# A two-layer attention kernel on eight cores: loads in long rows, a null-key product on TensorE, one rounded max row, a new order

## Chip, cores and metric

The kernel runs on the 8 cores of one Trainium2 chip. Each core works alone on two of the sixteen sequences (B = 2, T = 512 tokens, D = 128 features, fp32). The metric is the device time of the slowest core in microseconds, as median of several runs.

## What is computed

Two layers over x; each is an attention gated by a feed-forward branch. In layer 0 (16 heads of 64) one K is shared by all heads and is also V, and a learned null key stands ahead of it. In layer 1 (16 heads of 8) each head has its own Q, K and V.

```python
xn = layernorm(x)
q = (xn @ Wq) split into 16 heads, times 64 ** -0.5
kv = concat([null_kv, xn @ Wkv])                # K and V at once
s = softmax(causal(q @ kv.T)) @ kv @ Wout
g = silu(silu(xn @ wg.T) * (xn @ wu.T) @ wd.T)  # weights int32 / 127
x = x + s * g
xn = layernorm(x)
s = softmax(causal(q1 @ k1.T)) @ v1 @ W_proj + b_proj   # 16 heads of 8
g = silu(((relu(s0[..., None] * W1 + b1) * W2).sum(-1) + b2) @ Wout1 + bout)   # s0 = xn @ Win + bin
x = x + s * g
```

## The kernel before

A step has a name, a sequence and one or more of the eight PSUM banks: `sm.0.3.1@0:54` is step sm of layer 0, pair 3, part 1, of sequence 0, in banks 5 and 4. One list, `ORDER` (L107), names all steps of both sequences. Each engine walks through it and does its own part of each step, so the list sets the order on TensorE, VectorE, ScalarE, GpSimd and SyncE alike; semaphores per bank (`filled`, `drained`) and some others hold the parts together. Sequence 1 of layer 0 is laid over the end of sequence 0, and its end over layer 1 of sequence 0.

The steps of layer 0, for one sequence:

- `ln`, `nx`: VectorE takes mean and variance (L771 to L779), GpSimd raises the variance to -0.5 (`rstd`, L462), VectorE normalizes the four 128-token blocks (L786).
- `xt`: TensorE transposes them (L1010); ScalarE copies the result twice (`xf`, and `x_lead` rounded to fp32r), VectorE makes the remainder `x_rest` (L792).
- `cut.0` to `cut.3`: weights are split into a rounded part and a remainder (L724, L725) for products of three fast matmuls; `cut.0` is Wq, `cut.1` the feed-forward weights, `cut.3` those of layer 1.
- `kv`: K (L1017), copied by ScalarE, remainder by VectorE (`k_rest`, L799, L800). `vs`: V and, for all 16 heads, the score of the null key (`s_null`, L1034, L807, L808). The null key's columns come from `cut.2`: GpSimd multiplies Wq by the null row (`by_null`, L506) and VectorE sums it (L744).
- `prep0.p`: Q of a head pair (L1045 to L1050), remainder by VectorE (L816), rows moved by SyncE (L402 to L404).
- `sm`: scores with queries on partitions (L1079). VectorE masks them and takes the row maximum, with s_null as starting value (L852). `max`: GpSimd forms s_null minus maximum. `mt`: the maxima of four heads are transposed (L1106), copied by ScalarE as a rounded part, VectorE makes their remainder (L864), and SyncE puts both as rows into `q_max` (L423, four copies; layer 1 L425, two).
- `st`: scores again with keys on partitions, now less the maximum through the extra rows (L1122, L1123); ScalarE takes exp (L635), GpSimd masks and adds (L473, L487).
- `av0`, `den`, `denc`, `lt`, `rt`, `norm`, `out0`: product with V (L1176), denominators (L1192), transposes (L1206, L1213) around VectorE's reciprocals (L892 to L903), scaling (L1220, L909), output projection (L1230).
- `gate`, `up`, `down`: the feed-forward branch (L985 to L987, L1160). `warm.n`: n matmuls of 512 columns with no use for the result (L1025).

Layer 1 has the same pattern over four groups of four heads. SyncE's and ScalarE's queues start with all the loads (L384 to L390 and L543 to L547); ScalarE's activation table load (L550) stands behind its five issues.

## Time and profile before

| | us |
|---|---|
| median of 3 runs | 318.42 (318.19 to 319.25) |
| profiled execution | 320.6 |
| its span (slowest core, 0) | 318.9 |
| spans of all cores | 313.1 to 318.9 |
| TensorE, VectorE, ScalarE, GpSimd busy | 281.1, 214.1, 181.6, 100.7 |
| mean granted clock of TensorE, core 0 and core 5 | 0.936, 0.951 |

The page's busy tenths show in which fortieth of the span (8 us) an engine works; the chain of waits is read from the start, each piece being what the next one waited for. The clock row is what the throttle granted, 1.00 being 2.4 GHz; the duration of a known matmul shows which of the two levels it really had.

### The profile page before, as it was taken

How to read it: one execution, taken by the hardware profiler on the slowest of the kernel's cores; microseconds unless marked ns; L12 is line 12 of the kernel's file. 1: busy time of each engine (PE TensorE's matmuls, PEld its weight loads, DVE VectorE, ACT ScalarE, POOL GpSimd, SP SyncE). 2: the span in 40 equal slices, each digit the busy share in tenths (PEclk: the TensorE clock that was granted, in tenths of full speed). 3: DMA queues.
4: the chain of work that ended last, by engine and by line, in shares of the span. 5: the costliest groups of instructions: out<-in, count | busy, mean ns of one | idle time of the engine just before them, and what ended most of it. 6: DMA issues, size and time to landing. Idle time of an engine off the chain costs nothing.

```text
span 318.9 us, 5848 instructions; the slowest of 8 cores (313.1 to 318.9 us)
## 1 busy us (share of the span) xinstructions
PE 281.1 (88%) x1966; PEld 180.1 (56%) x1966; DVE 214.1 (67%) x740; ACT 181.6 (57%) x363; POOL 100.7 (32%) x146
## 2 busy tenths in 40 slices
PE   0079999899999799999999999998987989888983
PEld 0046685666765478857565656784743443435463
DVE  0569899778303898789577747598478697783054
ACT  1027579575766334466766594715766563658840
POOL 1430058395949100484929392002000000000000
PEclk9999999999999969999999999999798766795998
DMA  6916372231022022022220000000000000000002
GB/s 142 301 48 163 105 198 69 69 95 40 2 68 66 0 70 68 0 76 62 70 66 2 2 5 0 2 2 2 3 3 0 2 2 3 0 6 1 4 0 68
DMA packets 10717, 15.04 MB, mean 47 GB/s; under 512 B 1344, under 2 KB 5696, under 8 KB 10688
## 3 DMA queue, kind: packets, MB, share of 16 engines
q1 hardware_dynamic: 9072, 12.39, 13.7%
q10 hardware_dynamic: 1616, 2.28, 2.6%
q8 instruction: 16, 0.26, 0.3%
q14 instruction: 13, 0.11, 0.1%
HBM read 5.49 MB, written 0.52 MB: 19 GB/s over the span
## 4 chain that ended last, share of the span: by engine, by line
PE 68%; DVE 18%; issue 6%; ACT 4%; DMA 3%; POOL 1%; DVEq 0%; ACTq 0%; POOLq 0%
PE bank L1176 9%; PE bank L1122 7%; DVE bank L852 7%; PE bank L1123 6%; PE bank L1280 4%; PE bank L1079 4%; PE bank L1230 4%; PE bank L1094 3%; DMA x_b<-x_dram 3%; PE bank L1138 2%; PE bank L985 2%; PE bank L1025 2%; PE bank L986 2%; PE bank L987 2%; ACT probs L648 2%
## 5 line engine op out<-in xcount | busy, mean ns | idle before, releaser
L852 DVE CUSTOM_DVE_ANT_0 bank<-bank,res,s_null 128x128 f32<-128x128 f32 (+3 forms) x128 | 62.6, 555 | 6.0 <-PE bank L1079 5.4
L852 DVE CUSTOM_DVE_ANT_0 bank<-bank,res 128x512 f32<-128x512 f32 (+3 forms) x128 | 58.5, 525 | 10.9 <-PE bank L1094 9.9
L635 ACT ACTIVATE probs<-bank 128x384 f32<-128x384 f32 (+1 forms) x96 | 44.8, 532 | 20.5 <-PE bank L1123 20.0
L648 ACT ACTIVATE probs<-bank 128x384 f32<-128x384 f32 (+1 forms) x96 | 42.3, 542 | 8.2 <-PE bank L1138 7.9
L1122 PE MATMUL bank<-q_two,k_lead 128*128 128x256 f32 (+2 forms) x128 | 42.1, 345 | 0.4 <-DVE rowmax L852 0.3
L473 POOL TENSOR_SCALAR_AFFINE_SELECT probs<-probs 128x256 f32<-128x256 f32 x64 | 24.2, 407 | 48.6 <-ACT probs L635 48.5
L1123 PE MATMUL bank<-q_max,k_rest 128*128 128x256 f32 (+2 forms) x128 | 39.0, 323 | 0.0
L1176 PE MATMUL bank<-probs,v 128*64 128x512 f32 (+3 forms) x256 | 38.1, 439 | 0.0
L487 POOL TENSOR_TENSOR key_sum<-key_sum,probs 128x512 f32<-128x512 f32 (+1 forms) x32 | 33.4, 1043 | 2.5
L487 POOL TENSOR_TENSOR key_sum<-probs 128x768 f32<-128x768 f32 x16 | 29.3, 1832 | 1.7
L1122 PEld LDWEIGHTS bank<-q_two,k_lead 128*128 128x128 f32 x128 | 24.0, 188 | 8.7 <-issue 5.3
L541 ACT ACTIVATE o<-bank 128x512 f32<-128x512 f32 x24 | 14.3, 597 | 25.1 <-PE bank L1176 12.6
L1176 PEld LDWEIGHTS bank<-probs,v 128*64 128x64 f32 x256 | 16.2, 136 | 21.7 <-issue 19.3
L852 DVE DVE_READ_ACCUMULATOR2_ANT rowmax<- 128x1 f32 x192 | 27.1, 141 | 0.0
L1123 PEld LDWEIGHTS bank<-q_max,k_rest 128*128 128x128 f32 x128 | 24.2, 189 | 1.1
L1079 PE MATMUL bank<-k_lead,q_max 64*128 64x256 f32 (+2 forms) x128 | 20.8, 378 | 2.0 <-DVE rowmax L852 1.2
L541 ACT ACTIVATE q_two<-q_max 64x512 fp32r<-64x512 f32 x32 | 20.1, 630 | 0.7
L691 ACT ACTIVATE o<-bank,res 128x512 f32<-128x512 f32 x16 | 12.2, 778 | 12.5 <-PE bank L1249 12.5
L1079 PEld LDWEIGHTS bank<-k_lead,q_max 64*128 64x128 f32 x128 | 11.0, 186 | 12.5 <-issue 7.1
L1010 PE MATMUL bank<-res,xn_b 128*128 128x128 f32 x16 | 2.9, 313 | 17.1 <-DVE xn_b L786 17.0
L1230 PE MATMUL bank<-wout,o 128*128 128x128 f32 x128 | 17.9, 279 | 0.0
L1230 PEld LDWEIGHTS bank<-wout,o 128*128 128x128 f32 x128 | 16.2, 191 | 1.6 <-issue 0.8
(178 smaller groups left out, 484.8 us busy)
## 6 DMA issues: line engine op xcount, KB each, us to landing
q_two<-q_rest SPq DMA_DIRECT2D x32, 128.0 KB, 2.4
q_max<-q_max SPq DMA_DIRECT2D x16, 256.0 KB, 2.4
probs<-stg_dram SPq DMA_DIRECT2D x4, 512.0 KB, 5.2
res<-res_dram ACTq DMA_DIRECT2D x1, 576.0 KB, 7.2
x_b<-x_dram SPq DMA_DIRECT2D x2, 256.0 KB, 11.6
probs<-stg_dram ACTq DMA_DIRECT2D x1, 512.0 KB, 13.9
wout<-wout_dram ACTq DMA_DIRECT2D x1, 512.0 KB, 16.1
q_max<-max_t SPq DMA_DIRECT2D x32, 4.0 KB
```

The source lines that it names most:

```text
L473: last = nc.gpsimd.affine_select(pr[:, j], pr[:, j], [[0, 2], [1, P]], ALU.is_ge, 0.0, base=0, channel_multiplier=-1)
L487: nc.gpsimd.tensor_tensor(total[:, :, 384 - wide:384], (pr[:, :, P:T] if n == 0 else total[:, :, 384 - wide:384]), pr[:, :, at:at + wide], ...
L541: return nc.scalar.activation(out, in_, ACT.Copy)
L635: nc.scalar.activation(probs0[:, h % GH, a:b], ps[:, 0:b - a], ACT.Exp, scale=float(D0) ** -0.5).then_inc(drained(stp), 1)
L648: nc.scalar.activation(probs1[i][:, j, a:b], ps[:, 0:b - a], ACT.Exp, scale=float(D1) ** -0.5).then_inc(drained(name), 1)
L852: last = v.tensor_tensor_reduce(ps[:, at:at + w], ps[:, at:at + w], R("maskq")[:, T - w:T], 1.0, s_null[:, h, qb:qb + 1] if layer == 0 els ...
L1079: last = mm(bank(name)[:, at:at + w], q_max[rows, slot(2 * p), P * qb:P * qb + P], k_lead[rows, 0:w], start=True, stop=True)
L1122: mm(ps[:, o], k_lead[:, ks], queries(q_two[:, slot(h)], qs), start=True, stop=False)
L1123: last = mm(ps[:, o], k_rest[:, h % 2, ks], queries(q_max[:, slot(h)], qs), start=False, stop=True)
L1176: last = mm(ps[D0 * c:D0 * c + D0, P * kb:T], v0[:, kb, :], pr, start=kb == 0, stop=kb == 2, skip_group_check=True)
L1230: last = mm(ps[:, c], o0[:, p, c], wout[:, p, :], start=p == 0 and n == 0, stop=False, skip_group_check=True)
L1280: last = mm(ps[32 * j:32 * j + 32, P * kb:T], v1[i][:, kb, at:at + 32], pr, start=kb == 0, stop=kb == 2, skip_group_check=True)
```

## The change

- **Layouts.** x, the output, wout and wd lie in memory so that each partition's data is one row: x and the output in rows of 2 KB instead of four of 512 B. The result is turned back on the host.
- **Loads.** Wq comes in two loads (256 and 768 columns), the resident block in two (identity first). A transposed Wq (512 KB) is loaded as well; the null row is not. ScalarE issues seven loads, SyncE seven.
- **Null-key product.** The GpSimd product, VectorE's sum and `cut.2` go. A step `qn` multiplies transposed Wq by the null key's selection on TensorE (8 matmuls of 16 columns) and ScalarE copies 16 columns.
- **Wq's split** is done for the first two pairs in `cut.0`, for the rest in `cut.4`.
- **Filler.** `heat.12` and `heat.3` are 15 matmuls of 512 columns over a buffer that GpSimd sets to zero, ahead of and behind the first transposes. The 24 `warm` matmuls become 3, late in layer 1.
- **Max row.** The row maximum of layer 0 starts at a constant; a VectorE operation in step `max` takes the larger of it and s_null and rounds it (`top0`). One rounded row is transposed, copied and moved, and `k_rest` has one row of -1 instead of two. VectorE's part of `mt` goes; SyncE issues 2 copies instead of 4 per group, in layer 1 one instead of two.
- **Order and banks** are new throughout.

```diff
-    ln.0@0 nx.0@0 cut.0@0 xt.0@0:6 warm.3.0@0:1 cut.2@0 kv@0:4 vs@0:6 prep0.0@0:1 sm.0.0.0@0:24 prep0.1@0:5
...
+    ln.0@0 heat.12.0@0:1 nx.0@0 xt.0@0:3 heat.3.1@0:4 cut.0@0 kv@0:3 prep0.0@0:4 cut.4@0 sm.0.0.0@0:63 prep0.1@0:1
+    qn@0:0 sm.0.0.1@0:27 sm.0.1.0@0:04 sm.0.1.1@0:72 sm.0.0.2@0:15 cut.1@0 sm.0.1.2@0:03 null@0:6 vs@0:5 max.0.0@0
...
+        max_t0 = sb("max_t0", [GH * NB, 2, P], F32R)
+        top0 = sb("top0", [P, 2 * GH, NB], F32R)
...
-            ov = out_d.rearrange("b (n p) d -> b p n d", p=P)
-            sp.dma_start(x[0][:], xv[0]).then_inc(x_loaded[0], 16)
-            sp.dma_start(stage[:, 0:1024], stg_d[:, 0:1024]).then_inc(wq_loaded, 16)
+            sp.dma_start(x[0][:], x_d[0]).then_inc(x_loaded[0], 16)
+            sp.dma_start(stage[:, 0:2 * P], stg_d[:, 0:2 * P]).then_inc(wq_loaded[0], 16)
+            sp.dma_start(stage[:, 2 * P:1024], stg_d[:, 2 * P:1024]).then_inc(wq_loaded[1], 16)
             sp.dma_start(stage_i[:, 0:HID], wg_d).then_inc(ffn_loaded, 16)
             sp.dma_start(stage_i[:, HID:2 * HID], wu_d).then_inc(ffn_loaded, 16)
-            sp.dma_start(stage_i[:, 2 * HID:3 * HID].rearrange("p (c n) -> p c n", c=NHID),
-                         wd_d.rearrange("(c p) n -> p c n", p=P)).then_inc(ffn_loaded, 16)
...
-                    for c in range(2):
-                        src = (max_t0[:, g % 2] if layer == 0 else max_t1[i][:, g % tops1[i]])[:, c, :].bitcast(F32)
-                        if layer == 0:
-                            for odd in range(2):
-                                r, top = slot(GH * g + odd), (0 if odd else D0) + c
-                                sp.dma_start(q_max[top:top + 1, r:r + 2, :].bitcast(F32), src[8 * odd:8 * odd + 8]).then_inc(q_rows[i][g], 16)
-                        else:
-                            sp.dma_start(q1_st[i][24 + c:P:32, g % groups1[i], :].bitcast(F32), src).then_inc(q1_rows[i][g], 16)
+                    if layer == 0:
+                        for odd in range(2):
+                            r, row = slot(GH * g + odd), (0 if odd else D0)
+                            sp.dma_start(q_max[row:row + 1, r:r + 2, :].bitcast(F32),
+                                         max_t0[8 * odd:8 * odd + 8, g % 2, :].bitcast(F32)).then_inc(q_rows[i][g], 16)
+                    else:
+                        sp.dma_start(q1_st[i][24:P:32, g % groups1[i], :].bitcast(F32),
+                                     max_t1[i][:, g % tops1[i], :].bitcast(F32)).then_inc(q1_rows[i][g], 16)
                 elif kind == "proj":
...
+            nc.gpsimd.memset(wgu_rest[:].bitcast(F32), 0.0).then_inc(idle_made, 1)
             nc.gpsimd.memset(half_neg[:], -0.5).then_inc(setup_g, 1)
             nc.gpsimd.memset(k_rest[:].bitcast(F32), 0.0).then_inc(setup_g, 1)
+            pool.wait_ge(setup_g, 2)
+            nc.gpsimd.memset(k_rest[D0:D0 + 1, 0, :].bitcast(F32), -1.0).then_inc(setup_g, 1)
+            pool.wait_ge(setup_g, 3)
+            nc.gpsimd.memset(k_rest[0:1, 1, :].bitcast(F32), -1.0).then_inc(setup_g, 1)
...
-
-                        pool.wait_ge(wq_loaded, 16)
-                        pool.wait_ge(null_row_loaded, 16)
-                        nc.gpsimd.tensor_tensor(by_null, stg("wq").rearrange("p (h d) -> p h d", h=H),
-                                                null_row.unsqueeze(1).broadcast_to([P, H, D0]), ALU.mult).then_inc(by_null_made, 1)
-                        pool.wait_ge(by_null_made, 1)
-                        constants()
+                elif kind == "cut" and stp[1] == 4:
+                    constants()
...
 
-            nc.scalar.dma_start(res[:, 0:RES0], res_d[:, 0:RES0]).then_inc(res0_loaded, 16)
-            nc.scalar.dma_start(rows_in, st2_d).then_inc(null_row_loaded, 16)
+            nc.scalar.dma_start(res[:, 0:P], res_d[:, 0:P]).then_inc(ident_loaded, 16)
+            nc.scalar.dma_start(res[:, P:RES0], res_d[:, P:RES0]).then_inc(res0_loaded, 16)
+            nc.scalar.dma_start(stage[:, 1024:2048], stg_d[:, 1024:2048]).then_inc(nullsel_loaded, 16)
+            nc.scalar.dma_start(wq_turned, stg_d[:, 5120:6144].rearrange("p (c n) -> p c n", c=H // 2)).then_inc(wqt_loaded, 16)
+            nc.scalar.dma_start(rows_in, st2_d).then_inc(rows_loaded, 16)
+            nc.scalar.dma_start(wout[:], wout_d).then_inc(wout_loaded, 16)
             nc.scalar.dma_start(res[:, RES0:NRES], res_d[:, RES0:NRES]).then_inc(late_loaded, 16)
-            nc.scalar.dma_start(stage[:, 1024:2048], stg_d[:, 1024:2048]).then_inc(null_loaded, 16)
-            nc.scalar.dma_start(wout[:], wout_d.rearrange("(c p) n -> p c n", p=P)).then_inc(null_loaded, 16)
...
+                        copy(max_t1[i][:, g % tops1[i], :], ps[0:GH * NB, 0:P]).then_inc(drained(stp), 1)
                     else:
-                        copy(max_t0[:, g % 2, 0, :], ps[0:GH * NB, 0:P]).then_inc(top0_made, 1)
+                        copy(max_t0[:, g % 2, :], ps[0:GH * NB, 0:P]).then_inc(drained(stp), 1)
 
...
-            def cut_queries():
-
-                dve.wait_ge(wq_loaded, 16)
-                cut_weights(wq_lead[:].rearrange("p h n -> p (h n)"), wq_rest[:].rearrange("p h n -> p (h n)"), stg("wq"))
+            def cut_queries(pairs):
+
+                cols = slice(P * pairs.start, P * pairs.stop)
+                dve.wait_ge(wq_loaded[pairs.start > 0], 16)
+                cut_weights(wq_lead[:, pairs].rearrange("p h n -> p (h n)"), wq_rest[:, pairs].rearrange("p h n -> p (h n)"), stg("wq")[:, cols])
                 dve.sem_inc(wq_cut, 1)
...
-
...
-                                dve.wait_ge(p_arg_made, count(j, p_arg_made, old + 1))
-                        if layer == 0 and g == 0:
-                            dve.wait_ge(drained("vs"), after(i, "vs"))
...
+                        dve.wait_ge(drained("vs"), after(i, "vs"))
+                    old, j = (g - 2, i) if g >= 2 else (g + 2, i - 1)
+                    if j >= 0:
+                        dve.wait_ge(p_arg_made, count(j, p_arg_made, old + 1))
+                        dve.wait_ge(flow.filled(j, "mt", 0, old), nth(j, "mt", 0, old))
+                    own = s_null[:, GH * g:GH * g + GH, :].rearrange("p (b a) n -> p b a n", a=2)
+                    found = rowmax0[:, GH * (g % 2):GH * (g % 2) + GH, :].rearrange("p (a b) n -> p b a n", a=2)
+                    top = top0[:, GH * (g % 2):GH * (g % 2) + GH, :].rearrange("p (a b) n -> p b a n", a=2)
+                    v.tensor_tensor(top, own, found, ALU.max).then_inc(top_made, 1)
                 elif kind == "gate":
                     dve.wait_ge(th_made[0], count(i, th_made[0], stp[1] + 1))
...
+            def turned_null_product():
+
+                bank, filled, drained = flow.at(0)
+                pe.wait_ge(nullsel_loaded, 16)
+                pe.wait_ge(wqt_loaded, 16)
+                pe.wait_ge(drained("qn"), nth(0, "qn"))
+                for p in range(H // 2):
+                    at = P * p + 2 * H
+                    last = mm(bank("qn")[:, 0:H], wq_turned[:, p, :], stg("nullsel")[:, at:at + H], start=p == 0, stop=p == H // 2 - 1)
+                last.then_inc(filled("qn"), 1)
...
-                if kind == "xt":
+                if kind == "heat":
+
+                    pe.wait_ge(idle_made, 1)
+                    pe.wait_ge(drained(stp), nth(i, stp))
+                    for _ in range(stp[1]):
+                        last = mm(bank(stp)[:], wgu_rest[:, 0, 0], wgu_rest[:].rearrange("p a c n -> p (a c n)")[:, 0:T], start=True, stop=True)
+                    last.then_inc(heated, 1)
+                elif kind == "xt":
...
-                    tops = (rowmax0, rowmax1[i])[layer][:, GH * (g % deep):GH * (g % deep) + GH, :].rearrange("p h n -> p (h n)")
+                    tops = (top0[:].bitcast(F32), rowmax1[i])[layer][:, GH * (g % deep):GH * (g % deep) + GH, :].rearrange("p h n -> p (h n)")
...
-        "st2": np.ascontiguousarray(np.concatenate([rows(L0_attn_null_kv), bp_two, np.ones((P, P), f)], axis=1)),
+        "st2": np.ascontiguousarray(np.concatenate([bp_two, np.ones((P, P), f)], axis=1)),
         "wu": np.ascontiguousarray(a(L0_ffn_w_up).T),
```

TensorE, start of the program, before. `bank<-res,xn_b` are the transposes of x, `wq_lead` alone is filler:

```order
L1010 MATMUL bank<-res,xn_b 128x128 x4
L1025 MATMUL bank<-wq_lead 128x512 x3
L1017 MATMUL bank<-xf_b,res 128x512
L1034 MATMUL bank<-res,xf_b 128x80 x4
L1045 MATMUL bank<-x_lead_b,wq_lead 128x512
L1046 MATMUL bank<-x_lead_b,wq_rest 128x512
L1050 MATMUL bank<-x_rest_b,wq_lead 128x512
L1079 MATMUL bank<-k_lead,q_max 128x512 x2
```

The same place now; `probs 128x16` is the null-key product:

```order
L1024 MATMUL bank<-wgu_rest 128x512 x12
L1033 MATMUL bank<-res,xn_b 128x128 x4
L1024 MATMUL bank<-wgu_rest 128x512 x3
L1042 MATMUL bank<-xf_b,res 128x512
L1073 MATMUL bank<-x_lead_b,wq_lead 128x512
L1074 MATMUL bank<-x_lead_b,wq_rest 128x512
L1078 MATMUL bank<-x_rest_b,wq_lead 128x512
L1107 MATMUL bank<-k_lead,q_max 128x512 x2
...
L984 MATMUL bank<-probs 128x16 x8
```

Filler stands ahead of the transposes, and V with s_null (L1034) has left this place.

VectorE, start of the program, before (the rows L852 are the first row maxima):

```order
L786 TENSOR_SCALAR xn_b<-x_b,mv,rstd 128x128 x4
L724 CAST wq_lead<-probs 128x1024
L725 TENSOR_TENSOR wq_rest<-probs,wq_lead 128x1024
L792 TENSOR_TENSOR x_rest_b<-bank,x_lead_b 128x512
L744 TENSOR_REDUCE res<-probs 128x16
L799 TENSOR_TENSOR k_rest<-bank,k_lead 64x512
L800 TENSOR_TENSOR k_rest<-bank,k_lead 64x512
L807 COPY v<-bank 128x256
L808 COPY s_null<-bank 128x4x16
L816 TENSOR_TENSOR q_rest<-bank,q_max 128x512
L852 ISA bank,rowmax<-bank,res,s_null 128x512
```

The same place now:

```order
L787 TENSOR_SCALAR xn_b<-x_b,mv,rstd 128x128 x4
L793 TENSOR_TENSOR x_rest_b<-bank,x_lead_b 128x512
L723 CAST wq_lead<-probs 128x256
L724 TENSOR_TENSOR wq_rest<-probs,wq_lead 128x256
L800 TENSOR_TENSOR k_rest<-bank,k_lead 64x512
L801 TENSOR_TENSOR k_rest<-bank,k_lead 64x512
L817 TENSOR_TENSOR q_rest<-bank,q_max 128x512
L723 CAST wq_lead<-probs 128x768
L724 TENSOR_TENSOR wq_rest<-probs,wq_lead 128x768
L852 ISA bank,rowmax<-bank,res 128x512
```

Three quarters of the split of Wq stand behind the first Q and ahead of the first maximum; the copies of V and s_null have moved behind the first two pairs' maxima.

TensorE, from the last V product of sequence 0 to the transposed denominators, before:

```order
L1176 MATMUL bank<-probs,v 64x384 x2
L1176 MATMUL bank<-probs,v 64x256 x2
L1034 MATMUL bank<-res,xf_b 128x80 x4
L1079 MATMUL bank<-k_lead,q_max 128x512 x2
L1079 MATMUL bank<-k_lead,q_max 128x256 x2
L1079 MATMUL bank<-k_lead,q_max 128x384 x2
L1192 MATMUL bank<-probs,res 32x128 x4
L1192 MATMUL bank<-key_sum,res 32x384 x4
L1079 MATMUL bank<-k_lead,q_max 128x512 x2
L1206 MATMUL bank<-res,den_s 128x128 x4
```

The same place now:

```order
L1206 MATMUL bank<-probs,v 64x128 x2
L1107 MATMUL bank<-k_lead,q_max 128x512 x2
L1107 MATMUL bank<-k_lead,q_max 128x256 x2
L1107 MATMUL bank<-k_lead,q_max 128x384 x2
L1206 MATMUL bank<-probs,v 64x384 x2
L1206 MATMUL bank<-probs,v 64x256 x2
L1107 MATMUL bank<-k_lead,q_max 128x256 x2
L1107 MATMUL bank<-k_lead,q_max 128x512 x2
L1222 MATMUL bank<-probs,res 32x128 x4
L1222 MATMUL bank<-key_sum,res 32x384 x4
L1062 MATMUL bank<-res,xf_b 128x80 x4
L1236 MATMUL bank<-res,den_s 128x128 x4
```

The next sequence's first scores have moved ahead of the end of the last V product and ahead of the denominator; V with s_null (now L1062) has moved behind it.

## Rows read from the trace of the kernel before

**Rows 1.** The page: busy time of the span, busy tenths of VectorE, granted clock in 40 slices:

```profile
PE 281.1 (88%) x1966; PEld 180.1 (56%) x1966; DVE 214.1 (67%) x740; ACT 181.6 (57%) x363; POOL 100.7 (32%) x146
...
DVE  0569899778303898789577747598478697783054
...
PEclk9999999999999969999999999999798766795998
```

**Rows 2.** The chain of waits: start us, us, what; first 25 us of core 0:

```profile
0.81 9.72 DMA x_b<-x_dram
...
13.35 3.54 DVE xn_b L786 x4
...
18.80 1.65 PE bank L1025 x3
...
20.44 1.72 PE bank L1017 x2
...
23.59 0.70 DVE k_rest L800
...
24.62 0.50 PE bank L1079 x2
```

**Rows 3.** The timeline: GpSimd and VectorE at two normalizations; start us, us, engine, line:

```profile
13.28 2.34 POOL L506 TENSOR_TENSOR probs<-probs,o 128x1024 f32<-128x1024 f32 x1
...
220.28 0.66 POOL L513 MEMSET key_sum<- 128x668 f32 x1
...
220.36 1.22 DVE L786 TENSOR_SCALAR xn_b<-x_b,mv,rstd 128x128 f32<-128x128 f32 x4 [0.59 <-POOL rstd L462]
```

**Rows 4.** Lines of core 0: xcount, ns min/median/max, first and last start us:

```profile
L786 DVE TENSOR_SCALAR xn_b<-x_b,mv,rstd x1: 2353/2353/2353, 13.3 to 13.3; 128x128 f32<-128x128 f32 x1
...
L1010 PE MATMUL bank<-res,xn_b x16: 271/273/446, 17.0 to 222.9; 128*128 128x128 f32 x16
...
L1017 PE MATMUL bank<-xf_b,res x4: 592/824/1061, 20.2 to 98.1; 128*128 128x512 f32 x4
```

**Rows 5.** The same view of the transposes on core 7:

```profile
L1010 PE MATMUL bank<-res,xn_b x16: 271/272/444, 14.4 to 220.4; 128*128 128x128 f32 x16
```

**Rows 6.** Busy time by stretch, core 0: PE, PEld, DVE, ACT, POOL, clock, DMA, GB/s:

```profile
0.00:5.00 5.00, 0.00 (x0) 0.00 (x0) 0.00 (x0) 0.00 (x0) 1.19 (x6) 1.00 0.51 105
...
108.00:112.00 4.00, 2.14 (x12) 1.28 (x11) 3.67 (x17) 1.86 (x3) 0.00 (x0) 0.89 0.00 0
...
112.00:116.00 4.00, 3.85 (x10) 2.55 (x9) 4.00 (x19) 1.09 (x2) 0.36 (x2) 0.50 0.46 135
...
260.00:264.00 4.00, 3.85 (x21) 1.86 (x21) 3.53 (x11) 2.55 (x7) 0.00 (x0) 0.50 0.03 6
```

**Rows 7.** DMA issues by line: KB each, median us from issue to landing:

```profile
res<-res_dram ACTq DMA_DIRECT2D x1, 576.0 KB, 7.2
...
out<-x_b SPq DMA_DIRECT2D x2, 256.0 KB, 2.3
```

**Rows 8.** Groups by line and shape: busy us, mean ns, idle before; the row maxima:

```profile
L852 DVE CUSTOM_DVE_ANT_0 bank<-bank,res,s_null 128x512 f32<-128x512 f32 x32 | 22.7, 755 | 1.0 <-PE bank L1079 0.7 <-DVE s_null L808 0.3
...
L852 DVE CUSTOM_DVE_ANT_0 bank<-bank,res 128x512 f32<-128x512 f32 x32 | 21.1, 721 | 3.1 <-PE bank L1094 2.2 <-issue 0.8
```

**Rows 9.** The timeline: issues, ScalarE's table load, the split of wq, the wait for vs:

```profile
6.17 1.06 SPq L390 DMA_DIRECT2D x_b<-x_dram  x1
...
6.18 1.28 ACT L550 ACT_TABLE_LOAD   x1 [6.18 <-issue]
...
16.52 0.90 DVE L724 CAST wq_lead<-probs 128x1024 fp32r<-128x1024 f32 x1
...
17.46 1.23 DVE L725 TENSOR_TENSOR wq_rest<-probs,wq_lead 128x1024 fp32r<-128x1024 f32 x1
...
36.13 2.87 SPq L423 DMA_DIRECT2D q_max<-max_t  x4
...
104.40 0.42 DVE L807 COPY v<-bank 128x256 f32<-128x256 f32 x1 [2.58 <-PE bank L1034]
```

233 lines of the change are left out of this document (120 added, 113 removed).

## Prediction, made before the changed kernel was run

> **What bounds the kernel now.** I read the page's busy line and clock row first [rows 1]. The reader should see that TensorE is busy for 281.1 of 318.9 us, that nothing runs on it for the first seventeen, that VectorE's row is full between 25 and 40 us and nearly empty around 90, and that the granted clock is full for the first hundred microseconds, dips near 110 and is ragged in the last third. Next comes the chain of waits at the start [rows 2]. Until 24.62 us it is one serial line: x lands at 10.5, statistics and 1/std, four normalizations, four transposes, three filler matmuls, the K projection, the cut of K, the first scores. No engine is full there, so each microsecond taken out of this line starts everything else a microsecond earlier.
>
> Does that arrive at the end? Two cores answer [rows 4, 5]. Core 0 transposes its first x at 17.0 and its last at 222.9 us, 205.9 apart; core 7 at 14.4 and 220.4, 206.0 apart. Core 7 began 2.6 us earlier (its x landed earlier) and kept it all for 200 us. Between those marks the kernel is a belt of fixed length behind a start of varying length. I therefore carry a gain at the start at its full value.
>
> Two more places matter. Around 104 us the first sequence's attention ends and the second's begins. VectorE idles 2.58 us before 104.40 for the product that gives s_null, TensorE then waits 1.9 us out of four, and the clock of the next four is 0.50 [rows 6, 9]. In the last third the same pattern returns, for example at 260 to 264 [rows 6].
>
> **The change, term by term** (gains in us, against the profiled execution).
>
> (1) x in long rows, residents in two loads. Now x (256 KB, 512 packets of 512 B) takes 9.72 us [rows 2], while the 576 KB that ScalarE issues at the same moment take 7.2 [rows 7]. So x is not last for its bytes: it shares the DMA engines with longer rows and gets the smaller turn. After, it has 128 rows of 2 KB and beside it 64 KB of identity, then rows of 4 KB. Upper bound on its landing: 0.8 + 7.2 = 8.0, the time of the larger neighbour now, gain 2.5. Lower bound: 0.8 + 2.3 = 3.1, a 256 KB transfer that has the engines to itself, as the output does [rows 7], gain 7.4. By bytes, two heads of queue served alike need 2 x 256 KB moved, and 5 us at 105 GB/s is 0.525 MB [rows 6]: x lands near 5.0. I take 5.5, nearer to the middle of the range, since the byte count is measured in this very stretch.
>
> The Trainium skill ("DMA: Bandwidth & Descriptors", Specifications) puts the smallest transfer for line rate at 512 B; x's rows have exactly that, so by the page longer rows bring no rate of their own. The output's 512 B rows, 256 KB in 2.3 us, agree with it; x's 9.72 beside a longer neighbour speak against it. By the page's rule alone the sum would be the first rival's 313.2.
>
> (2) The null-key product leaves GpSimd. The first of four normalizations takes 2.353 us [rows 4], as long as GpSimd's product over wq beside it, 13.28 to 15.6 [rows 3]; in layer 1 all four together take 1.22, with a GpSimd memset started just ahead [rows 3]. After the change GpSimd does memsets at this point, as in that row. 3.54 - 1.22 = 2.3; if a memset of that row's length (0.66) blocked as the product did, 1.6.
>
> (3) Filler and clock. The granted clock reads 1.00 here, but the durations show TensorE at its lower level (1.2 GHz) after 17 idle us: a transpose takes 446 ns against 271 later, the K projection 1061 against 592 [rows 4]. With 12 fillers ahead of the transposes (they wait only for GpSimd's first memset and the engine has nothing else) these should run at 2.4 GHz: half of the K projection's 1.72 is 0.9, the four transposes, 0.175 shorter each and partly overlapped, 0.4. Now three fillers start at 18.80 and the K projection follows on their end at 20.44; after, three stand right behind the transposes and wait for nothing, so they end under ScalarE's copies: 0.4. Sum 1.7, from 0 (the engine cools again between fillers and xn) to 1.9. The 12 fillers cost 12 x 0.55 (the 1.65 for three) = 6.6 us from about 2: done near 8.6. xn begins 2.8 us after x lands [rows 2] and takes 1.2, so it is ready near 9.0 and nothing is added.
>
> (4) wq cut in two. The first quarter hides under the K projection. The other three quarters now stand on VectorE ahead of the first row maxima: 3/4 of (0.90 + 1.23) [rows 9] = 1.6 lost, where before the whole cut lay under transposes and copies. VectorE is full from there to the first maximum, so I charge it whole; bounds 0.8 to 1.8. The reduction L744 that goes lay in an idle wait: 0.
>
> (5) Row maxima without s_null as operand: 755 against 721 ns [rows 8]. 0.034 for each of the 16 operations up to the first maximum is 0.5, less one small `top` operation, taken as 0.2: 0.3. Later in layer 0 VectorE is not last, 0.
>
> (6) One rounded max row. The first group's four copies hold SP 2.87 us [rows 9]; two are left, 1.4 gained, and a VectorE hop between ScalarE's copy and SP goes as well. The first transposed scores wait for these rows. Bounds 0 (TensorE has other work) to 1.7; I take 1.4. Behind them on SP's queue stand the row copies of prep0.2 and later, which go out earlier too: cover only, 0.
>
> (7) Order. gate.1 now comes behind the first transposed scores: three matmuls of 512 columns, 1.65 / 2 = 0.8 lost. The 21 later fillers that disappear stood mostly between 26 and 40 us, where VectorE is full [rows 1]; they are the slack that pays for the 8 small null-key matmuls (their weights are the last load but three; they wait behind the first scores, not ahead of them).
>
> Start: 5.5 + 2.3 + 1.7 - 1.6 + 0.3 + 1.4 - 0.8 = 8.8.
>
> (8) The turn at 104 us. Because the maxima no longer need s_null, `vs` moves behind the denominator, two score steps move in front of the last half of av0.7, and four instead of two stand ahead of the denominator. VectorE's 2.58 idle us can be filled. Full effect 2.6, and if TensorE's idle then stays short, the half-clock stretch of 4 us (2.0) goes too. Bounds 0 and 4.6. The chain of denominator, transpose, reciprocal and transpose stays and will leave some idle time: I take 2.5.
>
> (9) Layer 1 and the tail: eight VectorE hops and eight small copies fewer on paths that have other work, output in rows of 2 KB: 0.5 in all. The new order and banks may give or take more, see the rivals.
>
> Sum 8.8 + 2.5 + 0.5 = 11.8: the profiled execution's 320.6 becomes 308.8. The median of the runs, 318.42, lies 2.2 below that execution. If the 2.2 was x landing late on core 0 (2.6 us later than on core 7), the change removes it and 308.8 stands; if it was anything else, 306.6. I take the middle, **307.7 us**.
>
> **Rivals.**
> A: the loads share the memory by bytes and x lands no sooner; term 1 is 0. For it: all first loads start together and nothing is removed from them. Against it: 576 KB came before 256 KB. 307.7 + 5.5 = 313.2. Chance 0.12.
> B: ScalarE is late. It issues seven loads instead of five, and its table load follows the last issue, now at 6.18 [rows 9]. SP's sixth issue takes 1.06 [rows 9]; two more like it put the table's end at 6.2 + 2.1 + 1.3 = 9.6, and at twice the price each at 11.7, while the first copy of x is wanted near 10 (xn near 9.0, then the transposes). Up to 1.7 us lost, 309.4; together with a filler that does not keep the clock (the change does not do what it says), term 3 to 0, 311.1. Chance 0.15.
> C, the other sign: the new order leaves TensorE waiting longer in layer 1, and the clock follows. The price is read at 260 to 264: four microseconds at 0.50 cost 2.0. To eat 10.7 us the order must add five or six such stretches to the half dozen there, which it does as soon as waits for ScalarE and VectorE leave TensorE idle as at 108 to 112. For it: ScalarE and VectorE carry that part and every bank was reassigned. Against it: work there only shrinks. 318.4 + 2.6 = 321. Chance 0.05.
> D: the turn gives all of its 4.6 and layer 1 loses two of its half-clock stretches (4.0) through the shorter max path: 307.7 - 2.1 - 4.0 = 301.6. Chance 0.15.
> The forecast itself, 303.5 to 311: 0.53.
>
> **How the numbers follow.** Added bounds of the terms (low ends 2.5, 1.6, 0) pull up to 6 us toward slower, term 1 and 8 at their high ends 4 us the other way. The range 300.5 to 314.5 takes in A, B and D and leaves out C and the far ends of A and D, together about 0.2. A measurement of this kernel can tell about 0.3% (1 us) from no change. Faster 0.92: everything but C and a mixture of A with a bad layer 1; same 0.03; slower 0.05.
>
> **What would show it.** x's landing at 4 to 6.5 us (1); four normalizations in 1.2 us (2); K projection near 0.9 us (3); first scores near 15 us, the first transposed scores 8 to 9 us sooner than now (4 to 7); no half-clock stretch after the turn, shorter waits of TensorE there (8); distance between the marks of rows 4 some 3 us under 206, and less than 1 us of change from there to the end (9). The prediction is wrong if x still lands after 8 us, if ScalarE's table load ends after 10, or if the clock row of the last third has more low digits than now.

## The result and the profile after

The changed kernel takes 320.82 us (median of 13 runs, 319.3 to 321.73) beside 318.77 for the kernel before on the same chip. The ratio is 1.0057 with a 95% interval of 1.0037 to 1.0078: 0.6% slower, where 3.4% faster was forecast. The profiled execution took 319.33 us, its slowest core 317.6.

The page of the changed kernel, to be laid beside [rows 1]:

```profile
PE 288.1 (91%) x1976; PEld 182.6 (57%) x1976; DVE 206.3 (65%) x733; ACT 182.3 (57%) x364; POOL 96.0 (30%) x138
...
PEclk9657999999999999999999999999789798989998
```

TensorE is busy 7 us longer: 15 early fillers and eight null-key matmuls came, 21 late fillers went, and part of the start runs at half its clock. The clock row has a new hole in its second to fourth place, between 8 and 32 us, and has lost the one at the turn (a 6 between 112 and 120 us before).

The start on core 6, TensorE's and VectorE's timeline (start us, us, engine, line; in brackets the idle time and what ended it), which answers to [rows 2 and 4]:

```profile
4.64 0.87 DVE L765 BATCH_NORM_STATS2 stats<-x_b 128x6 f32<-128x128 f32 x4 [4.64 <-DMA x_b<-x_dram]
...
7.45 1.80 DVE L787 TENSOR_SCALAR xn_b<-x_b,mv,rstd 128x128 f32<-128x128 f32 x4 [1.20 <-POOL rstd L462]
...
11.97 2.04 PE L1042 MATMUL bank<-xf_b,res 128*128 128x512 f32 x2 [1.29 <-DVE x_rest_b L793]
...
16.20 0.80 PE L1107 MATMUL bank<-k_lead,q_max 64*128 64x512 f32 x2 [0.91 <-DVE k_rest L801]
...
18.38 3.43 PE L984 MATMUL bank<-probs 128*128 128x16 f32 x16
...
22.82 0.57 DVE L852 CUSTOM_DVE_ANT_0 bank<-bank,res 128x384 f32<-128x384 f32 x1 [2.20 <-PE bank L1107]
...
24.52 1.33 PE L1107 MATMUL bank<-k_lead,q_max 64*128 64x256 f32 x8 [1.46 <-DVE rowmax L852]
```

On the slowest cores, 6 now and 0 before, x lands at 4.64 instead of 10.53, and the first scores start at 16.20 instead of 24.62. As medians of the eight cores these are 4.0 instead of 8.6, and 15.2 instead of 22.8: the first scores come near 15 us, as forecast, and 7.6 us sooner. Then the gain melts. From the first scores to the transpose of the first maximum the kernel before takes 10.2 us on every core, the changed one 12.3 to 14.8, so 3.6 us are left. The eight narrow null-key matmuls hold TensorE 3.43 us on this core (1.96 to 3.43 on the eight), VectorE waits 2.20 for what stands behind them, and TensorE waits 1.46 in return. Busy time by stretch on the same core (PE, PEld, DVE, ACT, POOL, clock, DMA, GB/s) shows the clock of it:

```profile
8.00:10.00 2.00, 0.65 (x5) 0.68 (x6) 1.25 (x4) 0.00 (x0) 0.84 (x3) 1.00 1.01 293
10.00:12.00 2.00, 0.70 (x4) 0.26 (x3) 0.86 (x2) 1.08 (x2) 0.00 (x0) 0.73 1.01 270
14.00:16.00 2.00, 1.30 (x4) 0.48 (x2) 1.23 (x2) 1.23 (x3) 0.00 (x0) 0.50 0.93 308
20.00:22.00 2.00, 2.00 (x11) 1.96 (x12) 0.62 (x3) 0.61 (x2) 0.00 (x0) 0.50 0.95 290
22.00:24.00 2.00, 1.06 (x6) 0.52 (x6) 1.18 (x5) 1.94 (x4) 0.00 (x0) 0.50 0.96 271
28.00:30.00 2.00, 2.00 (x18) 1.96 (x17) 1.90 (x7) 0.28 (x1) 0.00 (x0) 1.00 0.00 0
```

After 5.45 us of filler TensorE is a third busy from 8 to 12 us, and from 11 to 28 it is granted 1.2 GHz. One core does not stand for the others here. On cores 0 and 7 that stretch is only about 17 to 24 us, and their first maximum's transpose comes at 26.8; on cores 3 and 5 it lasts from about 17 to 27, on cores 1, 2 and 4 it comes twice, from about 11 to 14 and 18 to 28, and on these six the transpose comes at 28.7 to 30.7.

To see where the rest goes I cut the span at six marks that are found in every kernel: the transposes of a group's maxima and the last transposes of x. Here they are in TensorE's timeline, first in the changed kernel (core 0), then in the kernel before (core 5):

```profile
26.82 0.27 PE L1136 MATMUL bank<-res,top 128*16 128x128 f32 x1 [0.30 <-issue]
...
78.56 0.27 PE L1136 MATMUL bank<-res,top 128*16 128x128 f32 x1
...
111.26 0.28 PE L1136 MATMUL bank<-res,top 128*16 128x128 f32 x1
...
170.17 0.27 PE L1136 MATMUL bank<-res,top 128*16 128x128 f32 x1
...
203.90 0.27 PE L1136 MATMUL bank<-res,rowmax 128*16 128x128 f32 x1
```

```profile
32.64 0.28 PE L1106 MATMUL bank<-res,rowmax 128*16 128x128 f32 x1
...
81.21 0.27 PE L1106 MATMUL bank<-res,rowmax 128*16 128x128 f32 x1
...
114.19 0.41 PE L1106 MATMUL bank<-res,rowmax 128*16 128x128 f32 x1
...
168.97 0.27 PE L1106 MATMUL bank<-res,rowmax 128*16 128x128 f32 x1
...
202.94 0.27 PE L1106 MATMUL bank<-res,rowmax 128*16 128x128 f32 x1
```

The stages, in us, median of the eight cores of one profiled execution each: A from 0 to the first maximum of sequence 0; B to its fourth; C (the turn) to the first of sequence 1; D to its fourth; E to the second of layer 1; F to the last transposes of x; G to the end.

| kernel | ratio to before (95%) | A | B | C | D | E | F | G |
|---|---|---|---|---|---|---|---|---|
| before | 1 | 32.9 | 48.6 | 33.9 | 54.6 | 34.0 | 16.8 | 93.5 |
| changed | 1.0057 (1.0037 to 1.0078) | 29.3 | 51.9 | 32.7 | 58.9 | 33.7 | 18.7 | 91.4 |
| e1 long rows alone | 0.989 (0.9807 to 0.9974) | 31.8 | 48.6 | 33.8 | 54.8 | 33.9 | 16.8 | 93.3 |
| e10 the same again | 0.9899 (0.9859 to 0.9938) | 31.0 | 50.2 | 33.5 | 54.4 | 33.9 | 16.8 | 95.8 |
| e2 all, old order behind the start | 0.992 (0.9879 to 0.9961) | 28.4 | 49.5 | 34.3 | 55.4 | 33.8 | 16.8 | 93.8 |
| e9 e1 and null key on TensorE | 1.0026 (0.9992 to 1.0059) | 33.9 | 48.6 | 33.5 | 54.7 | 33.9 | 16.8 | 95.3 |
| e11 e9, early filler, split Wq | 1.004 (1.0008 to 1.0071) | 34.2 | 48.6 | 33.5 | 54.4 | 34.0 | 16.7 | 95.7 |

Changed against before: A -3.6, B +3.3, C -1.2, D +4.3, E -0.3, F +1.9, G -2.1, together +2.3 us, near the 2.05 between the medians. Inside one profiled execution B and F lie within a few tenths on every core, but for e10's B (49.9 to 51.8), and D of the changed kernel is 58.9 on all eight, whatever its start was. Core 0 of the changed kernel is 3.9 us ahead of core 6 at the first maximum and 3.9 at the end. The belt of the prediction is real; the change made it longer, 195.9 us from B to F instead of 187.8. G differs most from core to core, 93.2 to 96.4 in the kernel before, so a difference of 2 us there between two profiles says little.

Why D is longer, the waits in that stage (engine, line, releaser: us in total, times, longest), the changed kernel first, then before:

```profile
ACT probs L634 <- PE bank L1153: 14.3, 15, 2.3
...
ACT o L534 <- PE bank L1206: 4.7, 3, 2.2
```

```profile
ACT probs L635 <- PE bank L1123: 9.3, 11, 2.8
...
ACT o L541 <- PE bank L1176: 2.7, 2, 2.1
```

ScalarE waits longer for TensorE in the new order, so it is not what got slower. TensorE's own idle time is 0.6 us of 58.9 and nothing before. Measured from each start to the next on its timeline, the same 48 + 48 transposed-score matmuls take 1.4 us more, the 48 products for the row maxima 1.0 more, layer 1's first four 0.75 more, and the small product of `s1` (0.9) has moved in from the next stage. The time is spread over many seams of TensorE's queue; I found no single wait that holds it.

### The profile page after: what moved, and what is told of

Same layout as the page of the kernel before. It is cut to its first block and busy times, and to the rows that moved or that the text cites. A ratio compares the mean times of both kernels' runs of the same rounds, so it can differ in the third digit from the quotient of the medians.

```text
span 317.6 us, 5830 instructions; the slowest of 8 cores (313.7 to 317.6 us)
## 1 busy us (share of the span) xinstructions
PE 288.1 (91%) x1976; PEld 182.6 (57%) x1976; DVE 206.3 (65%) x733; ACT 182.3 (57%) x364; POOL 96.0 (30%) x138
## 5 line engine op out<-in xcount | busy, mean ns | idle before, releaser
L852 DVE CUSTOM_DVE_ANT_0 bank<-bank,res 128x384 f32<-128x384 f32 (+3 forms) x256 | 117.9, 523 | 24.5 <-PE bank L1122 10.9
L634 ACT ACTIVATE probs<-bank 128x512 f32<-128x512 f32 (+1 forms) x96 | 45.9, 530 | 25.4 <-PE bank L1153 24.9
L647 ACT ACTIVATE probs<-bank 128x384 f32<-128x384 f32 (+1 forms) x96 | 42.2, 540 | 4.5 <-PE bank L1168 4.3
L1152 PE MATMUL bank<-q_two,k_lead 128*128 128x256 f32 (+2 forms) x128 | 43.4, 354 | 0.9 <-DVE rowmax L852 0.5
L1206 PE MATMUL bank<-probs,v 128*64 128x256 f32 (+3 forms) x256 | 39.3, 441 | 0.1
L487 POOL TENSOR_TENSOR key_sum<-key_sum,probs 128x512 f32<-128x512 f32 (+1 forms) x32 | 32.2, 1005 | 2.5
L487 POOL TENSOR_TENSOR key_sum<-probs 128x768 f32<-128x768 f32 x16 | 29.3, 1831 | 1.7
L1206 PEld LDWEIGHTS bank<-probs,v 128*64 128x64 f32 x256 | 16.2, 136 | 21.6 <-issue 19.9
L1107 PE MATMUL bank<-k_lead,q_max 64*128 64x256 f32 (+2 forms) x128 | 23.9, 412 | 4.9 <-DVE rowmax L852 2.3
L852 DVE DVE_READ_ACCUMULATOR2_ANT rowmax<- 128x1 f32 x192 | 27.0, 141 | 0.1
L1107 PEld LDWEIGHTS bank<-k_lead,q_max 64*128 64x128 f32 x128 | 12.1, 199 | 16.8 <-issue 6.9
L817 DVE TENSOR_TENSOR q_rest<-bank,q_max 128x512 fp32r<-128x512 f32 x16 | 11.0, 690 | 12.6 <-ACT q_max L534 12.6
L534 ACT ACTIVATE q_max<-bank 128x512 fp32r<-128x512 f32 (+1 forms) x20 | 10.6, 529 | 8.9 <-PE bank L1078 8.8
## 6 DMA issues: line engine op xcount, KB each, us to landing
probs<-stg_dram ACTq DMA_DIRECT2D x2, 512.0 KB, 11.5
```

What stands on the lines that cost most here:

```text
L487: nc.gpsimd.tensor_tensor(total[:, :, 384 - wide:384], (pr[:, :, P:T] if n == 0 else total[:, :, 384 - wide:384]), pr[:, :, at:at + wide], ...
L534: return nc.scalar.activation(out, in_, ACT.Copy)
L634: nc.scalar.activation(probs0[:, h % GH, a:b], ps[:, 0:b - a], ACT.Exp, scale=float(D0) ** -0.5).then_inc(drained(stp), 1)
L647: nc.scalar.activation(probs1[i][:, j, a:b], ps[:, 0:b - a], ACT.Exp, scale=float(D1) ** -0.5).then_inc(drained(name), 1)
L852: last = v.tensor_tensor_reduce(ps[:, at:at + w], ps[:, at:at + w], R("maskq")[:, T - w:T], 1.0, -3e38, ALU.add, ALU.max, (rowmax0, rowmax ...
L1107: last = mm(bank(name)[:, at:at + w], q_max[rows, slot(2 * p), P * qb:P * qb + P], k_lead[rows, 0:w], start=True, stop=True)
```

## The experiments

Two theories at first. Theory 1: the clock at the start eats the gain. Theory 2: the new order loses behind the start. Theory 3, that the narrow null-key product is what the start pays for, came with them from the 3.43 us row.

### e1 and e10: the long rows alone

On the kernel before:

```diff
-            sp.dma_start(x[0][:], xv[0]).then_inc(x_loaded[0], 16)
+            sp.dma_start(x[0][:], x_d[0]).then_inc(x_loaded[0], 16)
-                    sp.dma_start(ov[i], x[i][:]).then_inc(out_stored, 16)
+                    sp.dma_start(out_d[i], x[i][:]).then_inc(out_stored, 16)
...
-        "x": a(L0_attn_x),
+        "x": np.ascontiguousarray(a(L0_attn_x).reshape(B * CORES, NB, P, D).transpose(0, 2, 1, 3)),
```

and the same for Wout and the down weights.

> The kernel before with one part of the change alone: x, the output, Wout and the down weights lie in long rows; order, banks, fillers, null-key product and maxima are those of before. If x's early landing carries to the end (the belt of the prediction), x lands at about 4.6 to 5 us instead of 10.5 and the time is 313 to 315, with GpSimd's null-key product (4.5 us, now beside the normalizations or ahead of them) keeping part of it. If what is won at the start is lost again because TensorE falls to 1.2 GHz there (theory 1: the clock at the start eats the gain), the granted clock shows 0.50 between 10 and 28 us also here and the time is 317 to 320. If the loss is the new order's (theory 2), this kernel has none of it and gives 312 to 315.

> The long rows alone once more, for a tighter interval: 0.985 to 0.992 of before. If the first four times were lucky, 0.992 to 1.0.

316.84 and 316.74 us, ratios 0.989 and 0.9899: 1% faster than before, and faster than the changed kernel. This is the best kernel of the study together with e2. x lands at 5.7 to 7.6 us on the eight cores, where it took 8.0 to 10.6 before, and A falls by 1 to 2. The timeline of core 4 shows a new collision:

```profile
9.89 2.96 POOL L503 TENSOR_TENSOR probs<-probs,o 128x1024 f32<-128x1024 f32 x1 [0.99 <-DMA o<-st_dram]
...
10.68 3.25 DVE L722 TENSOR_TENSOR wq_rest<-probs,wq_lead 128x1024 fp32r<-128x1024 f32 x1
...
14.04 1.65 PE L1022 MATMUL bank<-wq_lead 128*128 128x512 f32 x3 [2.81 <-DVEq L728]
```

On five of the eight cores GpSimd's product now meets the split of Wq instead of the normalizations, the subtraction takes 3.25 us instead of 1.23 [rows 9], and the fillers and the K projection wait for it. The clock stays at 1.00 up to the first maximum. The second profile, of the same kernel, shows a wait of its own in B on every core, for the copies of the two maximum rows (core 0, TensorE's waits):

```profile
PE bank L1119 <- DMA q_max<-max_t: 1.6, 1, 1.6
```

### e2: all mechanisms, old order behind the start

The table of the order is that of before from the step behind `sm.0.3.0@0` on; the start is the changed kernel's.

> The changed kernel with every mechanism kept (layout, heat, split weights, qn, one maximum row), and its order and banks up to the first product of the fourth pair (sm.0.3.0 of sequence 0); from there the order and banks of before stand, with their two remaining fillers. Theory 1 (the clock at the start): the half-clock stretch from 11 to 28 us is untouched, so the time stays within 1.5 us of the changed kernel's 320.8. Theory 2 (the new order loses after 30 us): the gap to before that was open at 30 us stays open, the last transposed scores of sequence 0 come at about 181 instead of 187, and the time is 312 to 316.

317.77 us, ratio 0.992 against 1.0057. The half-clock stretch is still there (0.50 from about 17 to 24 us on core 4, from about 11 to 28 on core 0), and the kernel is 1.4% faster than the changed one, beyond both intervals. So the new order behind the start costs 4.4 us on its own: B +2.4, D +3.5, F +1.9 against C -1.6 and G -2.4 in the table. Theory 2 stands, theory 1 as the whole cause falls.

### e3 and e4: more filler, no filler

e3 puts the missing fillers back and five more ahead of the K projection; e4 takes the early ones out.

```diff
-xt.0@0:3 heat.3.1@0:4 cut.0@0 kv@0:3 prep0.0@0:4 cut.4@0
+xt.0@0:3 heat.8.1@0:4 cut.0@0 kv@0:3 prep0.0@0:4 heat.3.2@0:7 cut.4@0
-sm.0.0.1@0:27 sm.0.1.0@0:04 ... sm.0.1.2@0:03
+sm.0.0.1@0:27 warm.8.0@0:5 sm.0.1.0@0:04 ... sm.0.1.2@0:03 warm.8.1@0:6
```

> The changed kernel with fillers put back on TensorE at the start: five more idle-bank matmuls ahead of the key product (heat.8.1 for heat.3.1), three behind prep0.0, eight behind sm.0.0.1, eight behind sm.0.1.2, one behind the first maximum and three behind prep0.2, 28 in all where before had 24. Theory 1: the granted clock stays near 1.00 from 10 to 28 us, the first transposed scores come at about 30 us instead of 35, and the time is 315 to 318. Theory 2: the clock may stay up but the end doesn't follow, 319.5 to 321.5. A third way: the clock still falls, and 28 fillers at 0.43 us each cost up to 6 us: 321 to 326.

> The changed kernel without its fifteen early fillers (heat.12 ahead of the transposes, heat.3 ahead of the key product). If they are only lost by the gap behind them (theory 1), the clock still falls and the time stays within 1 us of 320.8. If they hold the clock up to 10 us and that is worth something, transposes and key product are at 1.2 GHz and the time is 321 to 323. If they rather bring the fall forward, the half-clock stretch moves later or vanishes as in the kernel before, and the time is 316 to 319.

e3: 321.74 us, ratio 1.0009 (0.9958 to 1.006); e4: 323.0, 1.0072 (1.0023 to 1.0122). Neither can be told from the changed kernel. In e3 the clock does stay at 1.00 on cores 0, 4 and 5, but the fillers fill the time they save: core 4's first maximum comes at 27.9, where the changed kernel's best cores reach 26.8 with the half clock. In e4 the clock reads 1.00 throughout the start on six cores, and it helps nothing, for a reason under the last heading: A is 31.2, nearly 2 us later than with the filler. The two cores of e4 that are granted 0.50 for a while (2 and 6, from about 19 to 26 us) are the first to their maximum, at 28.6 and 28.4. The early filler is worth those 2 us at the start and no measurable time at the end.

### e5 and e6: stretches of either order

e5 has the old order from `sm.0.3.0@0` to `kv@1` only; e6 also from `prep0.3@1` to `prep1.0@1`, with the new one at the turn and from there to the end.

> The changed kernel with the order and banks of before in one stretch alone, from the fourth pair's first product (sm.0.3.0 of sequence 0) to the key product of sequence 1; the start and everything behind that product are in the new order. In the profiles so far the time from the first maximum's transpose to that key product is 63.2 to 63.4 us in the old order, 64.2 with the new mechanisms in the old order, and 68.5 in the new order, on every core. If that stretch is where the new order loses (theory 2a), this kernel gives 316 to 317.5 beside 320.8. If the new order had only moved work ahead there that the stretch behind takes back (theory 2b: kv to prep0.3 of sequence 1 takes 16.6 us in the new order and 20.0 in the old), the gap shrinks again behind the key product and the time is 319 to 321.

> All mechanisms of the change; new order up to sm.0.3.0 of sequence 0, old order to the key product of sequence 1, new order through the turn (to prep0.3 of sequence 1), old order to prep1.0 of sequence 1, new order to the end. If the stretches add up as in the profiles so far, the turn gives 3.4 us and the last stretch (from the last transposes on, 90.2 to 91.7 us in the new order, 93 to 94 in the old) 2 to 4 us against the kernel with the old order behind the start: 307 to 312. If each order's gain in one stretch is paid in the next (theory 2b), it lands with that kernel at 315 to 318.

e5: 326.13 us, ratio 1.0185 (1.0071 to 1.03), slower than the old order as a whole and most likely than the new one, whose interval it just touches. B falls to 49.6 as expected, C grows from 32.7 to 35.7, D stays 58.9; G is 96.4 in this profile, 5 more than in the changed kernel's, which is the largest part of the loss and not explained here. e6: 321.2, 1.0027 (0.9976 to 1.0078), with C 35.7 and D 56.6. So the two expectations were both too kind. The new order's short turn is not a property of its own steps there: behind the old B it takes 1.4 us more than the old turn (35.7 against e2's 34.3). That it needs what its own longer B has left done is the likely reason, not a shown one. An order must be judged from where two orders have done the same work to where they next have, and over more than one stage.

### e7 and e8: the null-key product moved

```diff
-prep0.0@0:4 cut.4@0 sm.0.0.0@0:63 prep0.1@0:1 qn@0:0
+prep0.0@0:4 qn@0:0 cut.4@0 sm.0.0.0@0:63 prep0.1@0:1
```

e8 is e6 with this edit and `vs` behind `sm.0.1.1`.

> The changed kernel with one edit: the turned null-key product (qn) stands right behind the first query product, in a gap where TensorE waits 0.9 to 1.5 us for VectorE, instead of behind the second. Theory 3 (qn's 1.9 to 3.4 us ahead of sm.0.0.1, which VectorE waits for 2.2 us, are on the path): the first maximum's transpose comes 1 to 2 us earlier and the time is 318.5 to 320. If VectorE's row maxima and splits set the pace of the start, nothing moves: 320.5 to 321.5. If Wq's turned copy lands later than about 14.5 us, the first scores wait for it and it is 1 to 2 us slower.

> The mixed order, with the turned null-key product behind the first query product and the value-and-null product (vs) behind sm.0.1.1, where TensorE waits 1.5 us for VectorE, instead of behind the null product of Wout. If TensorE's queue at the start is the path there (sm.0.0.0 to the first maximum's transpose takes 12.3 to 15 us in the new order, 10.2 in the old, which has neither product between them), this gives 2 to 3 us on top of the mixed order: 305 to 310. If VectorE is the path there, it equals the mixed order within 0.7 us.

e7: 323.39 us, ratio 1.0076 (1.0036 to 1.0116); the first scores come at 17.3 to 18.7 instead of 14.4 to 16.2 and the first maximum at 29.9 instead of 29.3. It is the third case. The transposed Wq lands at 15.6 us on core 0, and TensorE waits for it:

```profile
15.69 2.63 PE L987 MATMUL bank<-probs 128*128 128x16 f32 x16 [2.31 <-issue]
```

e8: 322.06, 1.0053 (1.0019 to 1.0087), the same story. The ratios cannot be told from the changed kernel's; only A says that its own place for the product is no worse than the others tried.

### e9, e11 and e12: the null-key product, on and off

e9 is e1 with the product on TensorE (`prep0.0 qn vs sm.0.0.0`, two maximum rows, everything else of before). e11 adds the early filler and the two steps of Wq. e12 is the changed kernel with one of the eight matmuls left:

```diff
-                for p in range(H // 2):
+                for p in range(1):
```

> The kernel with the long rows alone, plus one more part of the change: the null-key product as eight matmuls on TensorE (qn, and vs behind it, after the first query product) instead of GpSimd's multiplication and VectorE's reduction. Two maximum rows, one step for Wq, the fillers, order and banks of before. In the long-row kernel the GpSimd product (2.96 us) runs beside VectorE's split of Wq, whose subtraction takes 3.25 us, and the reduction takes 1.21. If taking it away shortens the start by what TensorE doesn't give back (qn 1.9 to 3.4 us), the first maximum's transpose comes up to 2 us earlier than there (30 to 33 us) and the ratio is 0.98 to 0.987; if TensorE's queue gives it all back, 0.988 to 0.992. In both cases the stretches behind the start, 48.6 us to the fourth maximum and 54.5 to 55 across sequence 1, stay as in the old order with two rows: the 49.5 and 55.4 of the kernel with all mechanisms in the old order would then be the one maximum row's.

> Long rows, null-key product on TensorE, early filler (12 and 3) and Wq in two steps, with the order, banks, two maximum rows and late fillers of before: all of the change but the one maximum row and the new order. If filler and split are worth what the prediction gave them (1.7 and -1.6 us), it equals the kernel without them within 0.5 us. If the early filler makes the granted clock fall to 0.50 soon after 10 us, as in every kernel here that has it and not in the one without, the first maximum comes 1 to 3 us later than without them. The stretches behind it stay at 48.6 and 54.5 to 55 us.

> The changed kernel with one of the eight matmuls of the turned null-key product left (the null scores are then computed from two heads' part alone; the rest of that product is left out). Theory 3 (the product of eight narrow fp32 matmuls is what turns the start's gain into the loss, by its own 1.9 to 3.4 us on TensorE and by TensorE staying or falling to 1.2 GHz behind it): the first maximum's transpose comes at 25 to 27 us instead of 26.8 to 30.7, and the ratio to before is 0.992 to 0.998. If the product only fills time in which VectorE is the pace (theory 1 as first written: gaps alone set the clock), the transpose stays at 27 to 30 us and the ratio at 1.003 to 1.008.

e9: 321.11 us, ratio 1.0026, against 0.9899 for the long rows alone. The step that was to gain 2.3 us loses 1.3%, some 4 us. A holds 2 to 3 of them, 33.9 beside 31.0 and 31.8; the other stages differ no more than those of e1 and e10 do. Core 1 of e9:

```profile
17.31 1.86 PE L974 MATMUL bank<-probs 128*128 128x16 f32 x16
...
19.68 1.12 PE L1040 MATMUL bank<-res,xf_b 128*128 128x80 f32 x8 [0.50 <-ACT res L536]
20.73 0.80 PE L1085 MATMUL bank<-k_lead,q_max 64*128 64x512 f32 x2
```

As long as the row maxima take s_null as an operand, the product and `vs` must stand ahead of the first score step: 3.4 us in TensorE's queue with ScalarE's copy between. Then the clock is granted 0.50 from about 21 to 27.5 us on this core, and for a while on six others, which it never is at this place in e1. Core 0 is granted 1.00 all the while and is the slowest to the first maximum (36.4 us): its 512-column matmuls take 0.63 us until 25 us. e11: 321.34, 1.004, the same within the intervals, so filler and split Wq bring nothing together; each alone could still be worth what the prediction gave it, 1.7 and -1.6. The clock of e11 does fall, from 8.5 to 11 us on and for 10 to 20 us in all, on every core, yet A is only 0.3 later than e9's. e12: 320.58, 0.9986 (0.9941 to 1.0031); its A is 29.2, that of the changed kernel. Seven eighths of the product away, the half-clock stretch is still there (core 7: 0.50 from about 11.5 to 15 and again from 18.4 to 28.6 us), and behind the place of the product, from 18 to 22 us, TensorE is busy 0.88 us of 4. So in the changed kernel the product mostly fills a gap up to the first maximum; theory 3 holds for e9's place, not for that one. At the end e12's interval lies just below the changed kernel's (1.0031 against 1.0037), so the product may still cost some 2 us there, though the stages of its profile do not show where.

B, C and D of e9 and e11 are 48.6, 33.5 and 54.4 to 54.7, e2's 49.5, 34.3 and 55.4. What e2 has on top is the one maximum row with its step on VectorE, besides the start's order, which ends before B is 5 us old. These three stages are 2.4 to 2.7 us longer with it.

### e13: the new order in layer 1 only

> The long rows alone, with the changed kernel's order and banks behind prep1.0 of sequence 1 only, where layer 1 of both sequences runs. From the last transposes to the end the new order took 88.5 to 92 us in most cores of five kernels, the old 93 to 96. If that gain is the order's own and not a gift of what the new order leaves behind at that point, this kernel takes 312 to 314 (ratio 0.975 to 0.983); if it depends on the state in which layer 0 ends, it equals the long rows alone (0.99). More maxima in one row are not part of it.

317.77 us, ratio 0.9935 (0.9902 to 0.9969), G 95.1 and no better than e1 or e10. The 2 us by which the changed kernel's G is shorter are not a property of the order there alone.

### e14: the K projection ahead of the split

The long rows alone, with `cut.0`, `warm.3.0` and `cut.2` moved from ahead of `kv@0` to behind it.

> The long rows alone, with the split of Wq and the three fillers moved behind the key product of sequence 0, so that x_rest and the key product no longer wait for them. In the long-row kernel the transposes stand at 10 to 14 us and the key product only at 15.5 to 17. If the start's gain is held back there by the split (a step of 3.25 us beside GpSimd's product), the key product comes at about 13 us and the time is another 1 to 2 us lower, ratio 0.983 to 0.988. If the split is needed just as early by the first query product, the first maximum's transpose stays at 30 to 32.5 us and the ratio at 0.989 to 0.992. If TensorE, with idle time now behind the key product, falls to 1.2 GHz as in the changed kernel, the transpose comes 1 to 2 us later and the ratio is 0.993 to 1.0.

326.71 us, ratio 1.0196 (1.0149 to 1.0243). None of the three cases was bad enough. The K projection does come at 13.0 on core 1, but VectorE takes its steps in the order written, and the split of Wq now stands behind the cut of K:

```profile
13.04 2.07 PE L1016 MATMUL bank<-xf_b,res 128*128 128x512 f32 x2 [1.90 <-DVE x_rest_b L791]
19.34 1.65 PE L1024 MATMUL bank<-wq_lead 128*128 128x512 f32 x3 [4.23 <-DVEq L730]
...
23.08 0.63 PE L1045 MATMUL bank<-x_lead_b,wq_rest 128*128 128x512 f32 x1
```

The engine idles 4.23 us, the first scores come at 24 to 29 us, and on this core the 512-column matmuls still take 0.63 us at 26 us.

## Why the prediction was wrong, by its own steps

(1) **x lands sooner: right.** 3.75 to 4.64 us on the eight cores, where 5.0 was forecast, and the first rival falls with it. The size was read on core 0, whose x landed last; as medians of the cores x lands at 8.6 before and 4.0 after, a gain of 4.6 and not 5.5. e1, e9 and e10 take it apart: with long rows alone the medians are 6.5 to 7.3, so 1.3 to 2.1 us are the rows' and the other 2.5 to 3.3 come from the smaller loads at the head of both queues. The Trainium skill ("DMA: Bandwidth & Descriptors", Specifications) puts the smallest transfer for line rate at 512 B, and by that page longer rows bring nothing; here they bring 1.3 to 2.1 us beside the same neighbours, so in this company the trace decides against the rule. The gain was then carried to the end at its full value. Along one belt that is so, but this change replaced the belt.

(2) **Null-key product off GpSimd, +2.3: right on GpSimd's side, wrong as a sum.** The four normalizations took 1.80 us on every core, not 1.22: GpSimd's memsets (0.53, 0.66 and 0.24 us from 7.48 on) lie beside them. That is 1.7 of the 2.3, near the low bound of 1.6. But the product on TensorE was costed at nothing in step (7), as lying in slack. Moved alone (e9) it costs 1.3%.

(3) **Filler and clock, +1.7: right on four cores of eight.** The transposes run at 2.4 GHz on every core (0.63 us for four). The K projection does so on cores 0, 3, 5 and 7, where it takes 1.10 us, near the 0.9 forecast; on the other four, core 6 among them, it takes 2.04, because the clock is granted 0.50 from 11 us on. Core 0:

```profile
11.26 1.10 PE L1042 MATMUL bank<-xf_b,res 128*128 128x512 f32 x2 [1.29 <-DVE x_rest_b L793]
```

So the low end of the term, "the engine cools again", came true on half the cores, and the slowest core is one of them. What no term had is the half-clock stretch up to 24 or 28 us, on all eight. e4 gives the filler about 2 us at the start and nothing at the end. ScalarE's table load, the second rival, ended between 6.1 and 7.5 and plays no part.

(4) and (5) **split of Wq and operand of the maxima:** e11 beside e9 shows no effect of filler and split together that could be told from 0.5%, and the prediction's sum of the two was 0.1 us. The maxima without s_null are what lets the product stand behind the first scores: e2, which has them, has an A of 28.4, e11, which has filler and split too but not them, 34.2. They were priced at 0.3 us and are worth several, with the start's order that they make possible; the two were not run apart.

(6) **One maximum row, +1.4: nothing gained where it was looked for, and a wait that no term had.** Two copies do hold SyncE 1.5 us instead of 2.87. But the kernel before did not wait for them: its copies were issued by 39.0 us, and TensorE came to the first transposed scores at 40.37, without a wait, from other work:

```profile
39.88 0.56 PE L1079 MATMUL bank<-k_lead,q_max 64*128 64x256 f32 x4
40.37 0.50 PE L1122 MATMUL bank<-q_two,k_lead 128*128 128x512 f32 x1
```

That is the term's low bound, "0 (TensorE has other work)"; only e10's profile has such a wait, 1.6 us. The price is the new rounding step on VectorE ahead of each transpose. In e2 TensorE waits for it on all eight cores at three of the eight transposes of layer 0, 0.8, 1.1 and 1.0 us; in e9, with two rows and the same order there, it waits at none. The second of them (core 4, the rounding, then the transpose 0.10 us after its end):

```profile
110.39 0.16 DVE L872 TENSOR_TENSOR top<-s_null,rowmax 128x16 fp32r<-128x16 f32 x1
...
110.65 0.27 PE L1139 MATMUL bank<-res,top 128*16 128x128 f32 x1 [1.12 <-issue]
```

Another 0.7 us lie ahead of e2's first transposed scores, where its start's order meets the old one, and two other intervals between maxima are 0.3 us shorter with one row. As a whole the old order is 2.4 to 2.7 us longer over B, C and D. In the new order only the first transpose has such a wait (0.3).

(7) **Order, -0.8: the step that failed most.** It was read at one place, `gate.1`, and the rest of the table was left to the rivals. e2 shows 1.4% (4.4 us) for the order behind the start, in B, D and F. Also the 21 later fillers were called slack for the null-key matmuls. In time they were; what their absence does to the clock stays open. Before, e1 and e10, which have them and no early filler, keep a clock of 1.00 up to the first maximum, and the changed kernel is granted half of it for 7 to 17 us there. But e11, which has both, falls for 10 to 20 us, and e4, which has neither, reads 1.00 on six cores. With the early filler every core in the table has such a stretch; of e3, which adds 28 more fillers, three cores have none. And e9, without the early one, falls on seven cores for 3 to 7 us behind its null-key product.

(8) **The turn, +2.5: right in kind, half in size, and not free.** C falls by 1.2 and the clock of the turn is 1.00 on all eight cores of the changed kernel (core 0, where [rows 6] had 0.50):

```profile
112.00:116.00 4.00, 4.00 (x25) 3.36 (x26) 4.00 (x10) 1.93 (x4) 0.00 (x0) 1.00 0.08 18
```

e5 and e6 show that the short turn does not come without the new B, which is 2.4 us longer than the old one with the same mechanisms (e2).

(9) **Layer 1 and the tail, +0.5:** F is 1.9 longer and G 2.1 shorter, together near 0. The third rival named the outcome (slower, 321 us, through the new order) with a chance of 0.05, but placed it in layer 1, through the clock; most of it happened in layer 0, in B and D, and without the clock, whose row is full there. That its 321 meets the 320.82 measured is luck.

In sum, the start was to give 8.8 us up to the first transposed scores and gave 4.9 (3.6 up to the first maximum), and the stages from B to F, which were to shrink by 2.5 to 3, grew by 8.1. The distance between two marks of the kernel before was taken as a constant of the kernel, when it is a constant of its order and steps, both of which the change replaced. The reading was right, since from the first maximum to the last transposes of x the eight cores of the kernel before lie within 1 us, and its use too wide.

## What to carry to other kernels

Take from a large change the part that one can price alone and run it alone: here the long rows gave 1% and the rest gave back 1.6. A table of orders cannot be priced at the two places that one has read; where TensorE's queue is full, its length is a sum of seams, and only a run tells it. Read a start on every core: here the same kernel ran its K projection in 1.10 us on four cores and in 2.04 on the others.

## What the runs showed of the hardware, unexpected

The granted clock does not tell the level at which TensorE works. Core 3 of e4 (no early filler) is granted 1.00 throughout, and its 512-column matmuls take 0.63 us and more, against 0.40 once warm; the stretch first, then the timeline:

```profile
16.00:20.00 4.00, 3.48 (x12) 2.75 (x13) 3.60 (x7) 2.54 (x5) 0.00 (x0) 1.00 0.80 271
```

```profile
17.84 0.63 PE L1077 MATMUL bank<-x_lead_b,wq_rest 128*128 128x512 f32 x1
...
31.74 0.40 PE L1004 MATMUL bank<-x_rest_b,wgu_lead 128*128 128x512 f32 x1
```

So a start can be slow in two ways, not yet at 2.4 GHz, or granted half of it; the clock row shows only the second, the durations both. The Trainium skill ("TensorE: Matmul & The Clock Gate", Part 1: The HAM clock gate) has an idle engine at 1.2 GHz by default and warmed by work; the durations of e4 agree, 0.63 us at 17.84 and 0.40 at 31.74.

A fp32 matmul with 16 columns is far from free: eight of them, 16 passes (the trace records each of them as two), take 1.86 to 3.43 us, 0.12 to 0.21 a pass. The four matmuls of 80 columns behind them, 8 passes, take 1.12, which is 0.14 a pass. So 16 columns cost nearly what 80 do. And VectorE's subtraction over 1024 columns took 3.25 us beside GpSimd's multiplication and 1.22 without it (e14), with both reading SBUF; moving work off GpSimd was aimed at the right neighbour, at the wrong price.
